# Gated cross-attention with a mixture of experts: the first context's maxima over pairs of banks, its statistics ahead of them, and the split of M in the first loop body

## The chip, the core and the metric

The kernel runs on one core of a Trainium2 chip. The core has a matrix engine (TensorE, PE in the rows; its weight loads are PEld), three engines for elementwise work (VectorE or DVE, ScalarE or ACT, GpSimd or POOL) and a queue (SyncE or SP) that issues most DMAs. Each engine works through its own list of instructions in order and waits at semaphores for the others. Matrix products land in PSUM, which has eight banks of 512 float32 columns; the other engines read them there. The metric is the device time of one execution in microseconds, lower is better.

## The reference

Sixteen batches of 56 query tokens attend, with 16 heads, to 1500 context keys each and to one null key. The result passes through a layer norm and a gate, and then a mixture of eight experts. What the change touches belongs to the attention:

```python
q = xn @ Wq
kv = cn @ Wkv
k, v = jnp.split(kv, 2, axis=-1)
...
sim = jnp.einsum('bhid,bhjd->bhij', q * scale, k)
...
attn = jax.nn.softmax(sim, axis=-1)
out = jnp.einsum('bhij,bhjd->bhid', attn, v)
out = out.transpose(0, 2, 1, 3).reshape(b, n, h * d)
out = out @ Wo
```

## The kernel before

A batch's 16 heads times 56 tokens are 896 query rows, each folded with the key weights so that scores are products of queries (qh, ql, the high and low float16 halves) with the normalised and transposed context (zTh, zTl). The 1500 keys are 12 chunks of 125. For each context the kernel first takes, for every query row, a maximum over keys from the high halves alone. That is 21 products of 128 rows by 500 keys (7 groups of rows times 3 blocks of keys; `NMX` is 21) which land in the two banks of X in turn, and each is reduced on VectorE into one column of `mx4`. The negated maximum (`mneg`) then goes by DMA into row 0 of qh, so that the true scores come out shifted. The 12 chunks of scores follow (`sim`, into the four banks of S), ScalarE's exponentials and copies, VectorE's subtraction of the high half (`sub`), and the products with the context (`pv`, into A).

A `body(b, ...)` on every engine handles context b and, between its pieces, prepares context b + 1 (maxima) and b + 2 (statistics, normalisation, queries). `body(-1)` is the prologue: it has no context of its own and does only context 0's maxima. Each `aux` call on TensorE there does one maximum's product, and after every second one a value step. The 16 value steps multiply Wo with WvT, head by head, into A; ScalarE copies four at a time to M (the tile early, `value_copy`), and eight more steps (L1383) make the null value's row. GpSimd splits M into halves Mh and Ml (L734, L735), which are read when the attention's output is projected, in body 2 and every second one after.

What sets the order is the code of each engine, written out by hand, with waits on counters. In `body(-1)` VectorE does three maxima in slot c = 0, then waits for the second context and the masks, turns 15 masks into columns (`mask_columns`, L974 to L977), takes the second context's 12 statistics (`stats`, L945), and goes on with the other 18 maxima. On TensorE, the product j waits until maximum j - 2 has been read, since X has two banks. The first context's queries lie in S[:, 2:4] until ScalarE has read their high half and null scores and VectorE their low half (L1113). On GpSimd, the split of M comes between `body(-1)` and context 0's null exponent (L561), ahead of all of `body(0)`. On SyncE, the DMA of mneg (L401) stands behind the load of the third context.

Of the kernel before, what the change touches and what calls it, by code (L numbers as in the profile page):

```python
# [5 lines left out]
def gated_cross_attention_moe_kernel(nc, x, ctx, mask, cols, rows, Wq, Wkv, Wo, wr, w1, b1, w2, b2,  # L6
# [50 lines left out]
    with es:  # L57
# [269 lines left out]
        def flags(b):  # L327

            return dict(main=b >= 0, prep=b + 1 < B, znext=b + 2 < B, load=b + 3 < B,
                        tail=b >= 1, b_ge2=b >= 2, y=b >= 2 and b % 2 == 0, t0y=b >= 3 and b % 2 == 1,  # L330
                        prev=b >= 0, wexp=(b >= 0 and b % 2 == 0 and b <= B - 4) or b == B - 3,
                        wload=(b >= 0 and b % 2 == 1 and b < B - 4) or b == B - 4,
                        clear=b == B - 4, residual=b == B - 3, tokens=b == B - 2, dispatch=b == B - 1)

# [15 lines left out]

        Y_BANKS = (A[0:TT, 0, :], A[0:TT, 1, :], X[0:TT, 0, :])
        Y_LAST = (A[0:TT, 1, 0:D], X[0:TT, 0, 0:D])

        block = es.enter_context(nc.Block())

# [137 lines left out]
        def _(pool):  # L493
# [124 lines left out]
            def body(b, p, f):  # L618
                if f["prep"] and f["main"]:
                    if f["tail"]:  # L620
                        wait_ge(pv_done, NC * b)
                        wait_ge(e_done, NC * b)
                    split(b + 1, 1 - p, ZC, split2_done, split2h_done)
                    rows = mbias[:, b + 1, :] if isinstance(b, int) else \
                        mbias[:, :, :].rearrange("p b c -> p (b c)")[:, bass.ds((b + 1) * NC, NC)]
                    pool.tensor_copy(mb[:, 1 - p, :], rows).then_inc(mb_done, 1)
                if f["znext"]:
                    wait_ge(stats_done, b + 3)
                    znorm()
                if f["tail"]:  # L630
                    total(b - 1, 1 - p)
                if f["tokens"]:
                    residual()
                if f["znext"]:
                    wait_ge(split2_done, b + 2)
                    centre(p)
                    wait_ge(zc_done, b + 3)
                    scale()
                if f["wexp"]:
                    split_expert(b)  # L640
                if f["residual"]:
                    ln_tiles(1, 1e-6, 0, TL)
                if f["dispatch"]:
                    scatter()
                if f["tail"]:
                    wait_ge(rb_in, 16 * b)
                    if f["b_ge2"] and p == 1:
                        wait_ge(y_ready, b - 1)
                    normalise(1 - p)
                if f["prep"] and f["main"]:  # L650
                    null_exponent(b + 1, 1 - p)
                if f["tokens"]:
                    tokens()
                    root(1)
                if f["znext"]:
                    if f["main"]:
                        wait_ge(pv_done, NC * b + ZC)
                    else:
                        pool.wait_ge(mask_ready, 2)
                    split(b + 2, p, 0, split1_done)  # L660
# [69 lines left out]

            body(-1, 1, flags(-1))

            pool.wait_ge(m_copied, 4)
            ch.link(pool.tensor_scalar(Mh[:, :, :], M[:, :, :], 1.0, 0.0, ALU.mult, ALU.add))  # L734
            pool.tensor_tensor(Ml[:, :, :], M[:, :, :], Mh[:, :, :], ALU.subtract).then_inc(m_split, 1)  # L735
            null_exponent(0, 0)
            for b in (0, 1):
                body(b, b % 2, flags(b))
# [200 lines left out]
        def _(dve):  # L939
# [3 lines left out]
            def stats(dst, src, n, done):  # L943
                for c in range(n):
                    ins = dve.bn_stats(dst[:, c, :], src[:, c, :])  # L945
                ins.then_inc(done, 1)
# [211 lines left out]
            def body(b, p, f):  # L1158
                nb, np_ = b + 1, 1 - p
                for c in range(NC):  # L1160
                    if f["prep"]:
                        for j in range(3 * c + first(c, p, f), min(3 * c + 3, NMX)):
                            reduce(nb, np_, j)
                    if c == 6 and f["prep"]:
# [50 lines left out]
                                          None, ALU.is_equal).then_inc(sel_done, 1)  # L1215
                    if f["dispatch"] and c == 3:
                        units()
                    if c == 0 and not f["main"]:
                        dve.wait_ge(ld_ctx[1], 16)
                        dve.wait_ge(ld_tail[1], 16)  # L1220
                        mask_columns(slice(1, B), ld_m)
                        stats(st, raw[:, 1], NC, stats_done)
                    if c == (4 if f["znext"] else 2) and f["tail"]:
                        reciprocals(b - 1)
                    if c == NC - 1 and f["y"] and not f["tokens"]:
# [1 line left out]

            dve.wait_ge(wt_copied, 6)
            dve.tensor_scalar(WvT[:, :, 0], WvT[:, :, 0], nv_c, None, ALU.subtract).then_inc(fold_v, 1)
            queries(0, 0, 0, S[:, 2:4, :], early=True)  # L1230
            queries(0, 0, 1, S[:, 2:4, :], early=True)
            for b in (-1, 0, 1):
                body(b, b % 2, flags(b))
            n0, PER = ch.n, 1
# [81 lines left out]
        def _(pe):  # L1316
# [90 lines left out]
            def pv(b, c, p, b_ge1, half):  # L1407

                if c == 0 and half == 0:
                    if b_ge1:  # L1410
                        pe.wait_ge(a_copied, b)
                        pe.wait_ge(a2_copied, b)
                    else:
                        pe.wait_ge(m_copied, 5)
                        pe.wait_ge(m_split, 1)
                k, n = c % PB, 0
                if half == 0:
                    pe.wait_ge(hi_done, NC * b + c + 1)
                for z, q, a in ((zh, Ph, 0), (zh, Ph, 1), (zl, Ph, 0), (zl, Ph, 1), (zh, Pl, 0), (zh, Pl, 1)):
                    if n // 3 == half:  # L1420
                        if n == 4:
                            pe.wait_ge(lo_done, NC * b + c + 1)
                        ins = mm(A[:, a, 0:HR], z[:, p, c, :], q[:, k, a * HR:(a + 1) * HR],  # L1423
                                 start=(c == 0 and n < 2), stop=(c == NC - 1 and n >= 4))
                    n += 1
                if half == 1:
                    ins.then_inc(pv_done, 1)
# [15 lines left out]
            def aux(b, p, c, part, f):  # L1443

                nb, np_ = b + 1, 1 - p
                if c < 7:
                    j = 3 * c + part
                    blk, t = divmod(j, RT)
                    if j == 0:
                        pe.wait_ge(zth_in[np_][0], turned(nb, np_))  # L1450
                        if f["t0y"]:
                            pe.wait_ge(y_done, b - 1)
                        if f["main"]:
                            pe.wait_ge(qlo_done, 2 * nb + 2)
                            pe.wait_ge(null_done, 2 * nb + 2)
                        else:
                            pe.wait_ge(qhi_done, 2)
                    if j >= 2:
                        pe.wait_ge(mx_red, NMX * nb + j - 1)
                    if j == 2 * RT:  # L1460
                        pe.wait_ge(zth_in[np_][1], turned(nb, np_))
                    mm(X[:, j % 2, 0:KB].rearrange("p (c k) -> p c k", k=CK), qh[:, np_, t:R:RT],  # L1462
                       zTh[:, np_, blk * KC:(blk + 1) * KC, 0:CK], start=True, stop=True).then_inc(mx_ready, 1)
                    if not f["main"] and j % 2:
                        value_step(4 + j // 2)
                if c == 7 and not f["main"] and part == 0:
                    value_step(14)
                    value_step(15)
                if c == 7 and part == 1 and not f["main"]:
                    for k in range(16, 16 + NP):  # L1470
                        value_step(k)
                if c == (8 if f["main"] else 10) and part == 2 and f["znext"]:
                    queries(b + 2, p, 0, True)
                    queries(b + 2, p, 1, True)

            def project(b, bank):

                pe.wait_ge(an_done, b)
                for h in range(H):
                    ah, al = (v[:, h, :, :].rearrange("d u n -> d (u n)") for v in (Anh, Anl))  # L1480
                    y = X[0:TT, bank, 0:D]
                    mm(y, ah, Mh[:, h, :], start=(h == 0), stop=False)
                    mm(y, ah, Ml[:, h, :], start=False, stop=False)
                    ins = mm(y, al, Mh[:, h, :], start=False, stop=(h == H - 1))
                ins.then_inc(y_ready, 2)
# [119 lines left out]
            queries(0, 0, 1, False, S[:, 2:4, :])  # L1605
            pe.wait_ge(fold_v, 1)
            pe.wait_ge(ld_wo, 16)
            for k in range(4):
                value_step(k)
            pe.wait_ge(wt_copied, 6)  # L1610

            iterate(pe, body, B - 2)

# [63 lines left out]
```

## Time and profile before

| what | value |
| --- | --- |
| median of 3 runs | 667.12 us (666.53 to 668.57) |
| the profiled execution's own time | 667.61 us |
| its span | 665.1 us |
| TensorE busy | 626.8 us, 94% |
| VectorE busy | 542.4 us, 82% |
| ScalarE busy | 430.9 us, 65% |
| GpSimd busy | 421.5 us, 63% |
| first true scores (L1403) start | 54.97 us |

The span is counted from the first to the last record on the core, so 2.5 us of the execution's own time lie around it. Times in the text are counted from the span's start. A busy share is an average over the whole span: it tells which engine the long, repeating part leans on, but the first 60 us look different and are read from the timelines. The granted clock is that of TensorE, 1.00 at 2.4 GHz and 0.50 at 1.2 GHz.

### The profile page before, as it was taken

The numbers are of one execution on the slowest core, as the hardware profiler recorded it, in microseconds if no ns is written. First come the engines' busy times: TensorE is split into PE (matmuls) and PEld (weight loads), VectorE is DVE, ScalarE is ACT, GpSimd is POOL, SyncE is SP. The second block draws the span as 40 slices with busy tenths as digits, with TensorE's granted clock in tenths as the row PEclk, the third lists the DMA queues.
The fourth block names the chain that finished last, engine by engine and source line by source line (L and its number), as shares of the span: only waits on it lengthen the run. The fifth ranks groups of instructions, "written<-read, shape, count | busy, mean of one in ns | idle before, by whom it ended". The sixth has DMA issues, their size and how long they took to land.

```text
span 665.1 us, 13739 instructions
## 1 busy us (share of the span) xinstructions
PE 626.8 (94%) x4446; PEld 365.2 (55%) x4446; DVE 542.4 (82%) x961; ACT 430.9 (65%) x521; POOL 421.5 (63%) x492
## 2 busy tenths in 40 slices
PE   3978999999899999999999999999999898999995
PEld 3735555556454565456545655565556454464785
DVE  5876989897888989897989798979798877866465
ACT  2405676766577666767676767676867466668754
POOL 7478644888557873686368737865649697536214
PEclk9958999999999999999999999999999999999999
DMA  9337162361718171817182713725280612102212
GB/s 249 56 100 65 31 51 70 71 92 26 83 29 141 28 94 28 127 42 94 28 101 68 68 54 78 91 38 57 59 110 28 143 28 49 28 3 71 60 42 61
DMA packets 84599, 45.60 MB, mean 69 GB/s; under 512 B 67554, under 2 KB 77858, under 8 KB 84570
## 3 DMA queue, kind: packets, MB, share of 16 engines
q1 hardware_dynamic: 83704, 44.35, 39.0%
q0 software_dynamic: 448, 0.80, 0.4%
q8 instruction: 17, 0.28, 0.2%
q10 hardware_dynamic: 418, 0.07, 0.1%
q14 instruction: 12, 0.10, 0.0%
HBM read 29.15 MB, written 2.52 MB: 48 GB/s over the span
## 4 chain that ended last, share of the span: by engine, by line
PE 52%; POOL 17%; DMA 11%; issue 7%; DVE 6%; ACT 3%; SPq 2%; POOLq 1%; DVEq 0%; ACTq 0%
PE S L1403 19%; PE A L1423 18%; PE X L1462 8%; DMA Rb<-r_scratch 3%; POOL An L543 3%; POOL z_lo L539 3%; DMA zTh<-z_hi 3%; DVE PP L1085 3%; DMA S<-Af 2%; POOL z_hi L533 1%; POOL Anh L545 1%; DMA r_scratch<-R 1%; POOL zf L524 1%; POOL zf L519 1%; POOL Anl L546 1%
## 5 line engine op out<-in xcount | busy, mean ns | idle before, releaser
L813 ACT ACTIVATE S<-S,mb 125x896 f32<-125x896 f32 x192 | 187.7, 978 | 166.6 <-PE S L1403 166.6
L1085 DVE TENSOR_TENSOR PP<-S,PP 125x896 f16<-125x896 f32 x192 | 208.2, 1085 | 47.2 <-ACT PP L818 46.5
L1151 DVE TENSOR_REDUCE mx<-X 128x1 f32<-128x500 f32 x336 | 215.5, 671 | 28.8 <-PE X L1462 22.7
L1423 PE MATMUL A<-PP,z_hi 125*128 125x448 f16 x768 | 207.9, 352 | 0.1
L818 ACT ACTIVATE PP<-S 125x896 f16<-125x896 f32 x192 | 175.7, 915 | 5.6
L1462 PE MATMUL X<-zTh,qh 128*128 128x500 f16 x336 | 130.0, 392 | 15.6 <-DVE mx L1151 8.3
L1423 PE MATMUL A<-PP,z_lo 125*128 125x448 f16 x384 | 121.0, 352 | 0.0
L1423 PEld LDWEIGHTS A<-PP,z_hi 125*128 125x128 f16 x768 | 75.0, 98 | 71.4 <-DVE PP L1085 0.6
L1403 PE MATMUL S<-qh,zTh 128*128 128x448 f16 x384 | 104.2, 353 | 2.5 <-DVE PP L1085 2.5
L1403 PE MATMUL S<-qh,zTl 128*128 128x448 f16 x384 | 104.0, 353 | 0.0
L1403 PE MATMUL S<-ql,zTh 128*128 128x448 f16 x384 | 103.9, 352 | 0.0
L543 POOL TENSOR_TENSOR An<-Af,Rb 128x896 f32<-128x896 f32 x16 | 33.3, 2083 | 78.2 <-DMA Rb<-r_scratch 78.1
L1462 PEld LDWEIGHTS X<-zTh,qh 128*128 128x128 f16 x336 | 44.1, 132 | 55.6 <-DVE mx L1151 16.7
L1403 PEld LDWEIGHTS S<-qh,zTl 128*128 128x128 f16 x384 | 37.5, 98 | 35.1
L1403 PEld LDWEIGHTS S<-ql,zTh 128*128 128x128 f16 x384 | 37.2, 97 | 35.5
L1423 PEld LDWEIGHTS A<-PP,z_lo 125*128 125x128 f16 x384 | 37.0, 96 | 32.2
L1403 PEld LDWEIGHTS S<-qh,zTh 128*128 128x128 f16 x384 | 33.9, 98 | 35.3 <-DVE PP L1085 16.7
L539 POOL TENSOR_TENSOR z_lo<-zf,z_hi 125x508 f16<-125x508 f32 (+1 forms) x31 | 50.1, 1617 | 4.6 <-POOL z_hi L533 3.7
L524 POOL TENSOR_TENSOR zf<-zf,rs 125x1536 f32<-125x1536 f32 x15 | 41.3, 2752 | 2.2 <-POOL zf L519 1.8
L519 POOL TENSOR_TENSOR zf<-raw,mu 125x1536 f32<-125x1536 f32 x15 | 41.3, 2752 | 0.2
L508 POOL TENSOR_TENSOR rs<-tmp,mhalf 125x12 f32<-125x12 f32 x15 | 34.1, 2274 | 2.3 <-POOL tmp L507 1.8
L1144 DVE BATCH_NORM_STATS2 st<-raw 125x6 f32<-125x128 f32 x168 | 34.8, 277 | 0.0
(255 smaller groups left out, 867.9 us busy)
## 6 DMA issues: line engine op xcount, KB each, us to landing
raw<-ctx_dram SPq DMA_DIRECT2D x14, 750.0 KB
Rb<-r_scratch SPq DMA_DIRECT2D x16, 448.0 KB, 3.6
wst<-in_w_dram SPq DMA_DIRECT2D x16, 256.0 KB
w<-in_w_dram SPq DMA_DIRECT2D x8, 256.0 KB
raw<-ctx_dram SPq DMA_DIRECT2D x2, 672.0 KB
early<-in_Wkv_dram SPq DMA_DIRECT2D x2, 512.0 KB, 8.7
xs_scratch<-Wo_s SPq DMA_DIRECT2D x1, 784.0 KB, 5.8
ys_scratch<-raw SPq DMA_DIRECT2D x3, 224.0 KB, 2.5
```

The source lines that it names most:

```text
L519: ins = pool.tensor_tensor(zf[:, :, :], raw[:, p], wide(mu[:, :]), ALU.subtract)
L524: ch.link(pool.tensor_tensor(zf[:, :, :], zf[:, :, :], wide(rs[:, :]), ALU.mult))
L539: pool.tensor_tensor(lo, z, hi, ALU.subtract).then_inc(done, 1)
L543: ch.link(pool.tensor_tensor(An[:, :, :], Af[:, :].rearrange("d (h n) -> d h n", n=NQ), Rb[:, :].rearrange("d (h n) -> d h n", n=NQ), ALU. ...
L813: act.activation(s, s, ACT.Exp, bias=mb[:, p, c:c + 1]).then_inc(e_done, 1)
L818: act.activation(Ph[:, c % PB, :].rearrange("p (a r) -> p a r", a=2), scores_of(c), ACT.Copy).then_inc(hi_done, 1)
L1085: dve.tensor_tensor(Pl[:, k, :].rearrange("p (a r) -> p a r", a=2), S[0:CK, 2 * (c % 2):2 * (c % 2) + 2, 0:HR], Ph[:, k, :].rearrange("p ( ...
L1144: ins = dve.bn_stats(st[:, k, :], raw[:, p, k, :])
L1151: dve.reduce_max(mx4[:, np_].rearrange("q k t -> q (k t)")[:, j:j + 1], X[:, j % 2, 0:KB], AX).then_inc(mx_red, 1)
L1403: ins = mm(S[:, 2 * (c % 2) + a, 0:HR], z[:, p, c, :], q[:, p, a * HR:(a + 1) * HR], start=(n == 0), stop=(n == 2))
L1423: ins = mm(A[:, a, 0:HR], z[:, p, c, :], q[:, k, a * HR:(a + 1) * HR], start=(c == 0 and n < 2), stop=(c == NC - 1 and n >= 4))
L1462: mm(X[:, j % 2, 0:KB].rearrange("p (c k) -> p c k", k=CK), qh[:, np_, t:R:RT], zTh[:, np_, blk * KC:(blk + 1) * KC, 0:CK], start=True, st ...
```

## The change

Three things move. First, context 0's maxima leave `body(-1)` and stand in loops of their own ahead of it. They go by pairs: `PAIRS` has ten pairs of products and a single one, and `MAX_BANKS` has three pairs of banks, X, S[:, 0:2] and S[:, 2:4], which take turns. VectorE reads both banks of a pair with one instruction. TensorE's pair i waits until pair i - 3 has been read, from the fourth on, and the third pair waits for the readers of the queries in S[:, 2:4]. Two value steps follow each of the first eight pairs, where one followed every second product; the four value steps ahead of the first product are gone from there. Second, VectorE's statistics of context 1 and the masks of contexts 1 to 15 come before the low halves of the queries and before every maximum. Third, GpSimd's split of M moves into `body(0)`, behind the split of the first expert, and the wait for it moves from context 0's first `pv` to `project`.

```diff
+        MAX_BANKS = (X, S[:, 0:2], S[:, 2:4])
+        PAIRS = [range(j, min(j + 2, NMX)) for j in range(0, NMX, 2)]
...
+                if f["msplit"]:
+                    pool.wait_ge(m_copied, 4)
+                    ch.link(pool.tensor_scalar(Mh[:, :, :], M[:, :, :], 1.0, 0.0, ALU.mult, ALU.add))
+                    pool.tensor_tensor(Ml[:, :, :], M[:, :, :], Mh[:, :, :], ALU.subtract).then_inc(m_split, 1)
...
-            pool.wait_ge(m_copied, 4)
-            ch.link(pool.tensor_scalar(Mh[:, :, :], M[:, :, :], 1.0, 0.0, ALU.mult, ALU.add))
-            pool.tensor_tensor(Ml[:, :, :], M[:, :, :], Mh[:, :, :], ALU.subtract).then_inc(m_split, 1)
...
-                    if f["prep"]:
+                    if f["prep"] and f["main"]:
                         for j in range(3 * c + first(c, p, f), min(3 * c + 3, NMX)):
                             reduce(nb, np_, j)
...
-                    if c == 0 and not f["main"]:
-                        dve.wait_ge(ld_ctx[1], 16)
-                        dve.wait_ge(ld_tail[1], 16)
-                        mask_columns(slice(1, B), ld_m)
-                        stats(st, raw[:, 1], NC, stats_done)
...
+            dve.wait_ge(zc_done, 1)
+            dve.wait_ge(ld_ctx[1], 16)
+            dve.wait_ge(ld_tail[1], 16)
+            stats(st, raw[:, 1], NC, stats_done)
+            mask_columns(slice(1, B), ld_m)
             queries(0, 0, 0, S[:, 2:4, :], early=True)
             queries(0, 0, 1, S[:, 2:4, :], early=True)
+            for i, js in enumerate(PAIRS):
+                dve.wait_ge(mx_ready, js[-1] + 1)
+                dve.tensor_reduce(mx4[:, 0].rearrange("q k t -> q (k t)")[:, js[0]:js[-1] + 1],
+                                  MAX_BANKS[i % 3][:, 0:len(js), 0:KB], AX, ALU.max).then_inc(mx_red, len(js))
...
                         pe.wait_ge(m_copied, 5)
-                        pe.wait_ge(m_split, 1)
...
-                    if not f["main"] and j % 2:
-                        value_step(4 + j // 2)
...
                 pe.wait_ge(an_done, b)
+                pe.wait_ge(m_split, 1)
...
-            for k in range(4):
+            pe.wait_ge(wt_copied, 6)
+            pe.wait_ge(zth_in[0][0], 16)
+            pe.wait_ge(qhi_done, 2)
+            steps = 0
+            for i, js in enumerate(PAIRS):
+                if i == 2:
+                    pe.wait_ge(qlo_done, 2)
+                    pe.wait_ge(null_done, 2)
+                if i >= 3:
+                    pe.wait_ge(mx_red, js[0] - 4)
+                if 2 * RT in js:
+                    pe.wait_ge(zth_in[0][1], 16)
+                for n, j in enumerate(js):
+                    blk, t = divmod(j, RT)
+                    ins = mm(MAX_BANKS[i % 3][:, n, 0:KB].rearrange("p (c k) -> p c k", k=CK), qh[:, 0, t:R:RT],
+                             zTh[:, 0, blk * KC:(blk + 1) * KC, 0:CK], start=True, stop=True)
+                ins.then_inc(mx_ready, len(js))
+                for k in range(steps, min(steps + 2, 16)):
+                    value_step(k)
+                steps = min(steps + 2, 16)
+            for k in range(16, 16 + NP):
                 value_step(k)
```

VectorE around the first maxima, before. WvT is the fold of the null value, st the statistics, ql the queries' low half, mx a maximum:

```order
L1229 TENSOR_SCALAR WvT<-WvT,cols_s 128x8
L1113 SCALAR_TENSOR_TENSOR ql<-S,rowmask,qh 128x448 x2
L1151 TENSOR_REDUCE mx<-X 128x1 x3
L974 CAST maskf<-mask_s 125x180
L975 TENSOR_SCALAR mbias<-maskf 125x180
L976 TENSOR_SCALAR mbias<-mbias 125x180
L977 TENSOR_SCALAR mcol<-maskf 125x180
L945 BN_STATS st<-raw 125x6 x12
L1151 TENSOR_REDUCE mx<-X 128x1 x18
L1169 TENSOR_REDUCE mneg<-mx 128x7
```

The same place now:

```order
L1228 TENSOR_SCALAR WvT<-WvT,cols_s 128x8
L949 BN_STATS st<-raw 125x6 x12
L978 CAST maskf<-mask_s 125x180
L979 TENSOR_SCALAR mbias<-maskf 125x180
L980 TENSOR_SCALAR mbias<-mbias 125x180
L981 TENSOR_SCALAR mcol<-maskf 125x180
L1117 SCALAR_TENSOR_TENSOR ql<-S,rowmask,qh 128x448 x2
L1238 TENSOR_REDUCE mx<-X 128x2
L1238 TENSOR_REDUCE mx<-S 128x2 x2
L1238 TENSOR_REDUCE mx<-X 128x2
```

Statistics and masks have moved from inside the maxima to ahead of the low halves, and each reduction writes two columns, from X and from two parts of S in turn.

TensorE behind the first context's queries, before (A takes the value steps):

```order
L1347 MATMUL A<-Wo_s,WvT 128x128 x4
L1462 MATMUL X<-zTh,qh 128x500 x2
L1347 MATMUL A<-Wo_s,WvT 128x128
L1462 MATMUL X<-zTh,qh 128x500 x2
L1347 MATMUL A<-Wo_s,WvT 128x128
```

And now:

```order
L1619 MATMUL X<-zTh,qh 128x500 x2
L1355 MATMUL A<-Wo_s,WvT 128x128 x2
L1619 MATMUL S<-zTh,qh 128x500 x2
L1355 MATMUL A<-Wo_s,WvT 128x128 x2
L1619 MATMUL S<-zTh,qh 128x500 x2
L1355 MATMUL A<-Wo_s,WvT 128x128 x2
```

The products start without four value steps ahead of them, and two value steps stand between pairs, which land in three places in turn.

GpSimd from the end of `body(-1)` on, before (t is the null exponent's argument):

```order
L539 TENSOR_TENSOR z_lo<-zf,z_hi 125x8x127
L734 TENSOR_SCALAR Mh<-early 128x2048
L735 TENSOR_TENSOR Ml<-early,Mh 128x2048
L561 TENSOR_TENSOR t<-mneg,mx 128x7
L531 COPY z_hi<-mcol 125x4
```

And now, at the end of `body(0)` (wa takes the expert's halves):

```order
L576 CAST wa<-wst 128x1024
L577 TENSOR_TENSOR wa<-wst,wa 128x1024
L650 TENSOR_SCALAR Mh<-early 128x2048
L651 TENSOR_TENSOR Ml<-early,Mh 128x2048
L564 TENSOR_TENSOR t<-mneg,mx 128x7
```

The split of M has moved behind the first expert's split, ahead of the next context's null exponent.

## Rows read from the trace of the kernel before

**Rows 1.** The page: busy times, granted clock in 40 slices, the maxima's group (mean in ns).

```profile
PE 626.8 (94%) x4446; PEld 365.2 (55%) x4446; DVE 542.4 (82%) x961; ACT 430.9 (65%) x521; POOL 421.5 (63%) x492
...
PEclk9958999999999999999999999999999999999999
...
L1151 DVE TENSOR_REDUCE mx<-X 128x1 f32<-128x500 f32 x336 | 215.5, 671 | 28.8 <-PE X L1462 22.7
```

**Rows 2.** The chain that ended last, 28 to 65 us: start, duration, what.

```profile
29.88 1.28 DVE ql L1113 x2
...
32.85 0.26 DVE maskf L974
...
33.96 2.32 DVE st L945 x12
...
38.27 0.97 PE X L1462 x2
...
50.70 1.15 PE A L1347 x4
51.85 3.28 PE A L1383 x16
55.13 1.15 PE S L1403 x6
```

**Rows 3.** Timeline of TensorE: start, duration, instruction, idle time before it and its releaser.

```profile
28.51 1.16 PE L1347 MATMUL A<-Wo_s,WvT 64*128 64x128 f32 x8
29.59 0.63 PE L1462 MATMUL X<-zTh,qh 128*128 128x500 f16 x2
30.16 0.48 PE L1347 MATMUL A<-Wo_s,WvT 64*128 64x128 f32 x2
...
36.92 0.63 PE L1462 MATMUL X<-zTh,qh 128*128 128x500 f16 x1 [3.34 <-DVE mx L1151]
...
54.97 0.54 PE L1403 MATMUL S<-qh,zTh 128*128 128x448 f16 x2
```

**Rows 4.** Windows: length, busy times by engine, granted clock, DMA share, GB/s.

```profile
30.60:34.00 3.40, 1.66 (x6) 0.69 (x5) 3.30 (x9) 0.24 (x1) 0.00 (x0) 1.00 0.34 77
33.60:36.90 3.30, 0.00 (x0) 0.00 (x0) 3.27 (x16) 0.00 (x0) 0.42 (x2) 0.58 0.43 122
40.00:46.80 6.80, 6.80 (x17) 3.06 (x17) 5.07 (x9) 0.61 (x2) 6.58 (x4) 0.50 0.26 104
58.40:61.80 3.40, 1.81 (x10) 0.75 (x9) 2.33 (x3) 3.37 (x8) 3.04 (x9) 1.00 0.00 0
...
55.00:56.00 1.00, 1.00 (x8) 0.54 (x6) 0.00 (x0) 0.00 (x0) 1.00 (x1) 1.00 1.10 212
46.00:47.00 1.00, 1.00 (x4) 0.62 (x4) 0.92 (x2) 0.21 (x1) 0.87 (x2) 0.50 0.06 27
```

**Rows 5.** Timeline of VectorE, columns as in group 3.

```profile
27.95 0.23 DVE L1229 TENSOR_SCALAR WvT<-WvT,cols_s 128x8 f32<-128x8 f32 x1 [0.72 <-ACT WvT L776]
...
40.56 1.26 DVE L1151 TENSOR_REDUCE mx<-X 128x1 f32<-128x500 f32 x2 [0.43 <-PE X L1462]
```

**Rows 6.** Tile S on VectorE, 70 to 83 us: durations in ns, least, median and most.

```profile
L1085 DVE TENSOR_TENSOR PP<-S,PP x4: 1080/1082/1082, 71.2 to 79.9; 125x896 f16<-125x896 f32 x4
```

**Rows 7.** DMAs: mneg's from issue to landing, and the null row's in 36 to 48 us.

```profile
DMA to landing us min/median/max: 2.8/2.8/2.8
...
mx<-nullrow SPq DMA_DIRECT2D x1, 3.5 KB, 3.5
```

**Rows 8.** Timeline of GpSimd, columns as in group 3.

```profile
52.57 1.90 POOL L734 TENSOR_SCALAR Mh<-early 128x2048 f16<-128x2048 f32 x1 [2.32 <-ACT early L825]
54.55 4.08 POOL L735 TENSOR_TENSOR Ml<-early,Mh 128x2048 f16<-128x2048 f32 x1
...
60.97 0.22 POOL L500 TENSOR_TENSOR tmp<-st 125x12 f32<-125x12 f32 x1
...
83.24 0.21 POOL L561 TENSOR_TENSOR t<-mneg,mx 128x7 f32<-128x7 f16 x1 [5.46 <-DVE mneg L1169]
```

More of the change, by code:

```diff
@@ L330, in flags @@
                         tail=b >= 1, b_ge2=b >= 2, y=b >= 2 and b % 2 == 0, t0y=b >= 3 and b % 2 == 1,
-                        prev=b >= 0, wexp=(b >= 0 and b % 2 == 0 and b <= B - 4) or b == B - 3,
+                        prev=b >= 0, msplit=b == 0, wexp=(b >= 0 and b % 2 == 0 and b <= B - 4) or b == B - 3,
                         wload=(b >= 0 and b % 2 == 1 and b < B - 4) or b == B - 4,
@@ L1445, in aux @@
                 nb, np_ = b + 1, 1 - p
-                if c < 7:
+                if c < 7 and f["main"]:
                     j = 3 * c + part
@@ L1452, in aux @@
                             pe.wait_ge(y_done, b - 1)
[L1453 to L1457, printed above, removed]
+                        pe.wait_ge(qlo_done, 2 * nb + 2)
+                        pe.wait_ge(null_done, 2 * nb + 2)
                     if j >= 2:
@@ L1463, in aux @@
                        zTh[:, np_, blk * KC:(blk + 1) * KC, 0:CK], start=True, stop=True).then_inc(mx_ready, 1)
-                    if not f["main"] and j % 2:
-                        value_step(4 + j // 2)
[L1466 to L1471, printed above, removed]
                 if c == (8 if f["main"] else 10) and part == 2 and f["znext"]:
@@ L1607, in _ @@
             pe.wait_ge(ld_wo, 16)
-            for k in range(4):
+            pe.wait_ge(wt_copied, 6)
[19 more added lines that the diff above has]
+            for k in range(16, 16 + NP):
                 value_step(k)
-            pe.wait_ge(wt_copied, 6)
             iterate(pe, body, B - 2)
```

## The prediction, on record before the changed kernel was run

> **What bounds the kernel now.** I read the page first, then the chain of waits, then TensorE's and VectorE's timelines around 28 to 65 us. The page says that TensorE is busy for 94% of the span and that its granted clock falls to about half in two of the forty slices, the third and fourth [rows 1]. So from about 65 us on the kernel is a TensorE pipeline that repeats, nothing in the change touches it, and whatever is saved ahead of it should come off the end one for one. The stage that the change rewrites lies ahead: it ends when the first scores (L1403) start at 54.97 us. The chain [rows 2] shows what sets that time: the queries' low halves on VectorE, two maxima, four mask steps and 12 statistics on VectorE, one more maximum, and then from 36.92 us nothing but TensorE, L1462 and L1347 in turn, then L1383, then the scores.
>
> The TensorE timeline says why it is TensorE from there on [rows 3]. It stands idle for 3.34 us ahead of 36.92, because X has two banks and VectorE spends that time on masks and statistics. The windows name the second reason [rows 4]: the granted clock is 1.00 until 34.0 and 0.58 on average over the idle stretch from 33.6 to 36.9, so it fell to its lower level (1.2 GHz) with TensorE idle, and it is back at 1.00 (2.4 GHz) only at 55. Between 40.0 and 46.8 TensorE is busy for all 6.8 us, at 0.50. At that clock two maxima's matmuls take 0.97 us [rows 2] and a value step follows them; VectorE needs 1.26 us for its two maxima and then waits 0.43 for TensorE [rows 5], so a period is 1.69 us.
>
> **Part 1, statistics and masks go ahead.** They leave the middle of the maxima and run right after the fold of WvT, which ends at 28.18 us. The fold starts at 27.95 and lasts 0.23 [rows 5]. The four mask steps run from 32.85 to 33.96, 1.11 us, the 12 statistics behind them 2.32 [rows 2]. VectorE had waited for ScalarE's null scores from 28.18 to 29.88, so 1.70 of this is free. Now: 28.18 + 2.32 + 1.11 = 31.6, then the two low halves 1.28 [rows 2] = 32.9 us for the first maximum, where it was 31.16. Cost 1.7 us, repaid by no interruption later. GpSimd takes up these statistics at 30.5 where it could at 36.28, 5.8 us sooner, nearly as much as the rest gains, so the next context's first half is not late.
>
> **Part 2, pairs of banks.** 21 reductions become ten of 1000 elements and one of 500. No row shows one of 1000. From 500 elements (671 ns on average [rows 1]) and the subtraction of 896, which reads PSUM too (1082 ns [rows 6]), the slope is 1.04 ns per element, so 1000 last 1.19 us; consecutive ones overlap by about 0.08 (two took 1.26 [rows 5] where 2 x 0.67 is 1.34), so each takes 1.11. Bounds: at best twice the bare slope of 500, 1.04; at worst two single ones, 2 x 0.59 = 1.18. Ten of 1.11 plus 0.59 is 11.7 us: the last maximum ends at 44.6 (43.9 to 45.3). The Trainium skill (VectorE: DVE Perf Modes, the section on the TRN2 errata) prices an instruction that reads PSUM at 120 cycles plus its elements at 0.96 GHz; that is 1.17 us for 1000 as an estimate, and the last maximum would end 0.6 us later. The trace disagrees for 500 elements, 0.59 us from one start to the next where the page's sum is 0.65, so I stay with the row.
>
> This needs TensorE to keep the pace. At 2.4 GHz a pair costs 0.57 (29.59 to 30.16) and two value steps 0.54 (eight records in 1.08 from 28.51 to 29.59) [rows 3]: 1.11 us, equal to VectorE's, and three pairs of banks give TensorE two pairs of lead. At 1.2 GHz a pair is 0.97 + 1.15 = 2.12 us [rows 2], and TensorE is the bound again.
>
> **Part 3, what follows the last maximum.** The negated maximum (L1169) and its DMA into qh: before, they were hidden, since the last maximum ended at about 51.4 and the DMA lands 2.8 us after its issue [rows 7], while L1383 kept TensorE busy for 3.28 us from 51.85 on [rows 2]. Now it is the path: the negated maximum at 44.6, its DMA issued at 44.8, landed at 47.6, scores at 47.7. A landing beside other traffic took 3.5 us [rows 7], and the next context's load is still moving at a tail of 27 GB/s from 46 to 47 us [rows 4], so up to 48.4. TensorE's last pairs have no value steps; the last matmul waits for the eighth pair's maximum and runs at 41.8; the eight steps of L1383 then take between half of 3.28 us and all of it, and TensorE idles from about 44.5 (43.6 to 45.3) to 47.7. Gain in the start of the scores: 54.97 - 47.7 = **7.3 us**.
>
> **Part 4, the clock at the scores.** That idle stretch of some 3.2 us is new and is as long as the one in which the clock fell before (3.34 us). I expect the lower clock there. Six score matmuls took 1.15 us at 2.4 GHz [rows 2], so 2.3 at 1.2: **1.15 us back**, on the path because ScalarE's first exponential waits for them. The queries and second scores behind them would double too. ScalarE has the first exponential, its copy and four steps for the queries to do ahead of the second exponential, so I count nothing for them and leave 0.3 to the range. Before, the clock rose as soon as dense work (L1383) had run, and I expect the same here.
>
> **Part 5, the split of M.** L734 and L735, 1.90 + 4.08 us on GpSimd, move behind the expert's split in body 0 [rows 8]. Ahead of them GpSimd gains: it starts context 2 when its statistics are ready. Its data land about 47 us [rows 4], statistics to 49.5, then the steps from L500 to the expert's split last what they did from 60.97 to 77.78 (83.24 less 5.46 of waiting), 16.8 us, so 66.3; the split of M ends at 72.3. GpSimd's next step waits for VectorE's second negated maximum and came at 83.24 [rows 8], in the new time at 77.1. Cover 4.8 us, cost nothing; without any cover it would be 6.0. Mh and Ml are read first in body 2, the wait on them that moved to project costs nothing. The moved pieces now run beside VectorE's busiest stage. VectorE's four subtractions from 71.2 to 79.9 us took 1080 to 1082 ns, the first with GpSimd busy and the last with it idle (from 77.78 on) [rows 6]. The Trainium skill (GPSIMD Engine Reference, Key points) says that GpSimd shares SBUF interfaces with VectorE and contends with some of its forms, those with two SBUF inputs among them. By that rule the moved 6.0 us could slow what VectorE does beside them; by the row it is nothing, and the sum goes by the row.
>
> **The sum.** 7.3 - 1.15 = 6.1 us off the profiled execution, 667.61 to 661.5. The runs' median is 0.5 lower, so the forecast is **661.0 us**.
>
> **Rivals.**
> 1. The clock never falls. For: from 58.4 to 61.8 TensorE is busy 1.81 of 3.4 us and the clock stays at 1.00 [rows 4]. Against: the new idle stretch is nearly empty. It gives 667.12 - 7.3 = 659.8.
> 2. The clock falls already in the first gap. TensorE does two pairs and four value steps to about 31.3 and can't go on before the low halves are read at 32.9, since the third pair's banks hold the queries: 1.6 us idle. Before the clock fell TensorE had been busy for 1.66 us in 30.6 to 34.0 [rows 4]; in the like stretch mine has some 2 us, part of it value steps that use 64 of the 128 rows [rows 3], so the gap could still bring the clock down. Then pairs 4 to 7 take 2.12 each from 35.1 to 43.6, three without value steps and VectorE behind them end at 47.4, scores at 50.5 and at 1.2 GHz: 4.5 - 1.2 = 3.3 us gain, 663.8.
> 3. Slower: the clock falls as above and stays low into the dense stage. The trace has it low from about 34.5 to 55, 20.5 us, with TensorE busy to the full in 40.0 to 46.8 [rows 4]. Each microsecond of dense work at 1.2 GHz costs half of one. 7.3 us are used up after 14.6 us; 20.5 cost 10.2, so 670.0. Against: it came back within L1383 and held through the scores.
> 4. The change does nothing for the end, because a later wait is set by something else, such as GpSimd. The 5.46 us that GpSimd waits ahead of 83.24 [rows 8] speak against it. It gives 667.
>
> **Chances.** Forecast 0.44, rival 1 0.17, rival 2 0.30, rival 3 0.04, rival 4 0.05. The range takes rival 1 and rival 2 with the bounds of the pair's price (0.7 either way) and the landing (0.7): 659.0 to 664.8. A measurement tells about 0.3%, 2.0 us, from no change; faster (under 665.1) has 0.88, same 0.07 (rival 4 and the end of rival 2), slower 0.05.
>
> **What would show it.** First maximum at 32.9 us, starts of the reductions 1.11 apart with no wait for TensorE; the last ends near 44.6; the scores begin near 47.7, released by the DMA; the granted clock is 1.00 to 45 and 0.50 for some 3 us from 48; GpSimd waits for VectorE ahead of the second null exponent. If reductions wait for TensorE after 35 us, rival 2 holds. I am wrong altogether if 1000 elements cost well over 1.18, or the time before the pipeline doesn't pass through to the end.

## The result, and the profile after

| | before | after |
| --- | --- | --- |
| median of 22 executions each | 667.07 us | 664.55 us |
| range of the executions | 663.6 to 671.3 | 660.4 to 669.2 |
| ratio, with 95% interval | | 0.9959 (0.9941 to 0.9976) |
| the profiled execution's own time | 667.61 us | 662.34 us |
| its span | 665.1 us | 659.9 us |

The change makes the kernel faster by 0.4%: 2.7 us by the ratio, 1.6 to 3.9 by its interval. 6.1 were forecast. The profiled execution gained 5.3 us. That difference is what the experiments are about: the profiled execution went almost as predicted, and many others did not go like it.

First the profiled execution. The timeline of TensorE, which answers to [rows 3], with the same columns:

```profile
29.41 0.61 PE L1619 MATMUL X<-zTh,qh 128*128 128x500 f16 x2 [0.91 <-ACT qh L841]
...
32.74 0.64 PE L1619 MATMUL S<-zTh,qh 128*128 128x500 f16 x2 [0.88 <-DVE ql L1117]
...
47.50 0.93 PE L1411 MATMUL S<-qh,zTh 128*128 128x448 f16 x2 [3.75 <-DMA qh<-mneg]
...
55.43 0.54 PE L1430 MATMUL A<-PP,z_hi 125*128 125x448 f16 x2
```

The scores start at 47.50 where 54.97 stood, and a DMA releases them. TensorE is idle for 0.91 us ahead of the first pair, for 0.88 ahead of the third, and for 3.75 ahead of the scores. VectorE, which answers to [rows 5], keeps one rhythm:

```profile
28.08 2.41 DVE L949 BATCH_NORM_STATS2 st<-raw 125x6 f32<-125x128 f32 x12
...
32.60 1.19 DVE L1238 TENSOR_REDUCE mx<-X 128x2 f32<-128x1000 f32 x1
33.71 2.29 DVE L1238 TENSOR_REDUCE mx<-S 128x2 f32<-128x1000 f32 x2
...
44.36 0.20 DVE L1173 TENSOR_REDUCE mneg<-mx 128x7 f16<-128x28 f32 x1
```

A reduction of 1000 elements lasts 1.19 us and starts 1.11 after the one before, and none waits for TensorE. The windows, as in [rows 4], show the clock high over the whole stage, falling within 47 to 48, and low once more late in the repeating part:

```profile
33.00:44.00 11.00, 10.29 (x57) 6.34 (x55) 11.00 (x11) 1.88 (x4) 10.61 (x6) 1.00 0.45 131
...
47.00:48.00 1.00, 0.50 (x2) 0.28 (x3) 0.82 (x5) 0.00 (x0) 0.07 (x1) 0.76 0.92 153
48.00:49.00 1.00, 1.00 (x5) 0.32 (x4) 1.00 (x7) 0.00 (x0) 0.00 (x0) 0.50 1.06 197
...
51.00:52.00 1.00, 1.00 (x28) 0.80 (x26) 0.07 (x1) 1.00 (x3) 0.69 (x4) 1.00 0.00 0
...
549.30:552.70 3.40, 3.40 (x10) 1.35 (x9) 2.35 (x4) 0.14 (x1) 1.31 (x2) 0.50 0.45 83
```

GpSimd, which answers to [rows 8], splits M in body 0 and still waits for VectorE afterwards:

```profile
68.44 4.08 POOL L651 TENSOR_TENSOR Ml<-early,Mh 128x2048 f16<-128x2048 f32 x1
...
76.90 0.21 POOL L564 TENSOR_TENSOR t<-mneg,mx 128x7 f32<-128x7 f16 x1 [4.38 <-DVE mneg L1173]
```

At the first product with the context (L1430, L1423 before) the gain is 6.34 us. This is the line of the kernel before that belongs to it:

```profile
61.77 0.54 PE L1423 MATMUL A<-PP,z_hi 125*128 125x448 f16 x2
```

The gain is 6.1 us still in body 14; there the low stretch at 549 us takes 1.3 of it, and 5.2 are left at the end of the span.

### The profile page after: what moved, and what is told of

Same layout as the page of the kernel before. It is cut to its first block, busy times and chain, and to the rows that moved or that the text cites. A ratio compares the mean times of both kernels' runs of the same rounds, so it can differ in the third digit from the quotient of the medians.

```text
span 659.9 us, 13741 instructions
## 1 busy us (share of the span) xinstructions
PE 621.0 (94%) x4446; PEld 362.2 (55%) x4446; DVE 540.9 (82%) x951; ACT 431.1 (65%) x521; POOL 421.6 (64%) x492
## 4 chain that ended last, share of the span: by engine, by line
PE 51%; POOL 17%; DMA 11%; issue 7%; DVE 6%; ACT 3%; SPq 2%; POOLq 1%; DVEq 0%; ACTq 0%
PE S L1411 19%; PE A L1430 18%; PE X L1466 7%; DMA Rb<-r_scratch 3%; POOL An L546 3%; DMA zTh<-z_hi 3%; POOL z_lo L542 3%; DVE PP L1089 2%; DMA S<-Af 2%; POOL z_hi L536 1%; POOL Anh L548 1%; DMA r_scratch<-R 1%; POOL zf L527 1%; POOL zf L522 1%; POOL Anl L549 1%
## 5 line engine op out<-in xcount | busy, mean ns | idle before, releaser
L1155 DVE TENSOR_REDUCE mx<-X 128x1 f32<-128x500 f32 x315 | 202.2, 670 | 26.4 <-PE X L1466 20.3
L1430 PE MATMUL A<-PP,z_hi 125*128 125x448 f16 x768 | 208.6, 353 | 0.1
L1466 PE MATMUL X<-zTh,qh 128*128 128x500 f16 x315 | 120.0, 381 | 11.0 <-DMA zTh<-z_hi 6.3
L1430 PE MATMUL A<-PP,z_lo 125*128 125x448 f16 x384 | 121.4, 353 | 0.0
L1430 PEld LDWEIGHTS A<-PP,z_hi 125*128 125x128 f16 x768 | 75.1, 98 | 71.7 <-DVE PP L1089 0.6
L1466 PEld LDWEIGHTS X<-zTh,qh 128*128 128x128 f16 x315 | 41.5, 132 | 47.5 <-DVE mx L1155 10.3
L1430 PEld LDWEIGHTS A<-PP,z_lo 125*128 125x128 f16 x384 | 37.2, 97 | 32.4 <-issue 0.4
```

The lines of the kernel that those rows point to most:

```text
L1155: dve.reduce_max(mx4[:, np_].rearrange("q k t -> q (k t)")[:, j:j + 1], X[:, j % 2, 0:KB], AX).then_inc(mx_red, 1)
```

## Experiments

In every table below the ratio is to executions of the kernel before that ran beside it, with its 95% interval. It is not the quotient of the two medians: for the small groups the two differ by up to 0.0024, as much as most of the variants differ among themselves. "Low" counts executions whose mean granted clock was 0.981 or less, which is 25 us or more at the lower clock (0.019 x 660 us, twice). The kernel before runs at 0.969 to 0.983.

The mean counts low stretches wherever they lie, so "low" is a rough sign of the one that matters here. Two of the single executions reported below, again4 and again5 of the changed kernel, show it. In again4 the clock was low from 17.5 to 27.7 us, ahead of the stage of the change, and it is the fastest execution of this kernel, 659.16 us with a mean of 0.986. In again5 the clock was low from 28.5 to 49.0, within that stage: 665.06 us with 0.980. The granted clocks in 40 slices, again4 first:

```profile
PEclk9699999999999999999999999999999999999998
```

```profile
PEclk9759999999999999999999999999999999999999
```

A fall of the clock within this stage, ahead of the scores, is called the early fall below. The profiled executions of warm_scores and lead4 have it with mean clocks of 0.985 and 0.984, and are not counted as low.

**The changed kernel again.** The same code, 12 executions; four more single ones, again2 to again5, ran at other times, each with a profile.

> The changed kernel once more, unchanged. The profiled execution of it went as the prediction's steps say (scores at 47.5 us, 5.3 us less in all), but the median of 22 executions gained only 2.5 us. Theory T (TensorE's clock decides the rest): in a second profiled execution the clock falls at other places or for longer, the mean granted clock of the executions spreads from 0.97 to 1.00, and the time follows it. Rival R (something else, such as DMA landings or GpSimd, differs between executions): the clock's low stretches are like those of the first profile, and the time still spreads by 8 us. T expects a median near 664.5 with low stretches in the first 60 us or in bodies 12 to 15.

> The changed kernel, one more look for an execution in which the clock falls in the first gap. If it does: pairs behind the fall 2.1 us apart, scores at 50 to 52 us. If not: scores near 47.7, as in the five looks before.

It gave 663.36 us, ratio 0.9957 (0.9925 to 0.9988), 5 of 12 low; its executions range from 660.2 to 668.4. All executions of this kernel in the study make 38: 18 are low, with a median of 666.6 us, and 20 are above, with a median of 661.9. Mean clock and time correlate with -0.77. But the clock is not all: the 20 above 0.981 range from 659.2 to 666.7 us too. The single ones took 659.84 (clock 0.996), 662.89 (0.991), 659.16 (0.986) and 665.06 us (0.980). With the two profiled above they make six profiles, of which I had expected about every second to show an early fall; one does. In the other five the scores start from 47.3 to 48.6. The one that does is again5. Its TensorE timeline:

```profile
29.03 1.02 PE L1619 MATMUL X<-zTh,qh 128*128 128x500 f16 x2 [0.91 <-ACT qh L841]
29.98 1.22 PE L1355 MATMUL A<-Wo_s,WvT 64*128 64x128 f32 x4
31.13 1.04 PE L1619 MATMUL S<-zTh,qh 128*128 128x500 f16 x2
...
48.08 2.34 PE L1391 MATMUL A<-Wo_s,nvrep 128*112 128x128 f32 x16
53.17 0.55 PE L1411 MATMUL S<-qh,zTh 128*128 128x448 f16 x2 [2.75 <-DMA qh<-mneg]
```

and its windows:

```profile
28.00:29.00 1.00, 0.12 (x5) 0.01 (x2) 1.00 (x7) 1.00 (x3) 0.00 (x0) 0.73 0.05 10
34.00:48.00 14.00, 14.00 (x40) 7.44 (x40) 8.55 (x8) 1.88 (x4) 9.73 (x6) 0.50 0.38 119
```

The clock fell in the 0.91 us ahead of the first pair, the same idle time that left it at 1.00 in the profile above, and not at 33 to 35 us as I had expected. Pairs with value steps then start 2.12 us apart, and VectorE waits for them:

```profile
38.65 1.20 DVE L1238 TENSOR_REDUCE mx<-S 128x2 f32<-128x1000 f32 x1 [0.93 <-PE S L1619]
```

The scores start at 53.17, 1.8 us sooner than before instead of 7.5, and 1.8 is the gain at L1430 too. TensorE is busy for the whole 14 us and the clock doesn't come back in them.

**Work in the idle times.** Matmuls whose result nobody reads keep TensorE busy where it would wait; nothing else changes, and VectorE's part stays as it is.

```diff
+            def warm(n, bank):
+                for i in range(n):
+                    mm(A[:, bank, 0:HR], Gh[:, i % H, :], xTh[:, 0:HR], start=True, stop=True)
...
+            pe.wait_ge(xt_copied, 2)        # warm_gap, warm_both, warm_first
+            warm(4, 0)
             steps = 0
...
                 if i == 2:
+                    warm(7, 1)              # warm_gap, warm_both, warm_third
...
             for k in range(16, 16 + NP):
                 value_step(k)
+            pe.wait_ge(m_copied, 4)         # warm_scores, warm_both
+            warm(17, 1)
```

Ahead of the scores alone, and in all three places:

> The changed kernel with 17 extra matmuls of 448 columns into an idle bank of A between L1391 and the first scores, about 3.2 us of work in a stretch that is idle for 3.75 us. T: the clock holds through the scores, which take 1.15 us and not 2.3; profiled time 1.1 to 1.3 us less than the changed kernel in a like execution, median 1 to 2 us less. R: no difference.

> As warm_scores, and with 4 more such matmuls ahead of the first pair (0.9 us idle there) and 7 ahead of the third pair (0.9 to 1.5 us idle). T, in the form that in many executions the clock falls already in this first gap (rival 2 of the prediction, 3.3 us gained instead of 6.1): the spread shrinks and the median falls to about 660, 6 to 7 us under the kernel before. If the first gap is harmless: the same as warm_scores.

In both of the first gaps, in the first alone, and in the third pair's alone:

> The changed kernel with the 11 extra matmuls in the two gaps ahead of the first and the third pair alone, none before the scores. If the fall in the first gap (half of the executions of the changed kernel had a mean granted clock of 0.981 or less, with a median of 666.8 against 662.1 of the others) is what kept the median down: nearly all of warm_both's gain, median 661 to 662.5, mean clocks above 0.982. If both gaps have to be filled: 664.

> The changed kernel with the 4 extra matmuls ahead of the first pair alone, where TensorE is idle for 0.9 us. again5 showed the clock falling at 28.5 us, right there, and the pairs then 2.12 us apart from the first on. If this gap is the cause: the gain of warm_gap, ratio 0.989 to 0.991, no mean clock under 0.982. If the gap ahead of the third pair is: as the changed kernel, ratio 0.996, half of the mean clocks under 0.982.

> The changed kernel with the 7 extra matmuls ahead of the third pair alone (0.9 to 1.6 us idle). My rival 2 named this gap. If it was right about the place: ratio 0.989 to 0.991; if again5 shows the usual place: ratio 0.996. If each gap brings the clock down at some executions, both kernels come out between, about 0.993.

| extra work ahead of | median us | ratio | low |
| --- | --- | --- | --- |
| nothing (again) | 663.36 | 0.9957 (0.9925 to 0.9988) | 5 of 12 |
| the scores | 666.1 | 0.9977 (0.9949 to 1.0005) | 4 of 12 |
| first pair, third pair, scores | 661.0 | 0.9889 (0.9849 to 0.9928) | 0 of 7 |
| first pair, third pair | 660.87 | 0.9894 (0.9869 to 0.9918) | 0 of 6 |
| first pair | 663.41 | 0.9941 (0.991 to 0.9973) | 5 of 10 |
| third pair | 658.78 | 0.9905 (0.9874 to 0.9936) | 0 of 6 |

Work ahead of the scores alone shows no gain, where 1 to 2 us were expected. Its own profile shows why; window and timeline:

```profile
33.00:34.00 1.00, 1.00 (x6) 0.49 (x5) 1.00 (x2) 0.00 (x0) 1.00 (x1) 0.74 0.36 92
...
52.05 0.55 PE L1411 MATMUL S<-qh,zTh 128*128 128x448 f16 x2 [0.29 <-DMA qh<-mneg]
```

The third pair starts at 32.22 there, after 1.49 us of idle time, and the clock fell about 33.5. None of the 12 executions has a mean clock above 0.988, so such a fall may have been in most of them. With work ahead of the first pair only, the clock fell at 32.8, as the third pair's gap ended, and stayed low for 17 us:

```profile
32.75 1.04 PE L1626 MATMUL S<-zTh,qh 128*128 128x500 f16 x2 [0.94 <-DVE ql L1117]
...
34.00:49.00 15.00, 15.00 (x46) 8.58 (x47) 10.35 (x10) 1.88 (x4) 10.08 (x6) 0.50 0.36 115
```

With the third pair's gap filled alone:

```profile
28.00:47.00 19.00, 14.43 (x76) 8.53 (x76) 16.03 (x30) 3.73 (x8) 15.08 (x19) 1.00 0.49 126
...
47.53 0.86 PE L1411 MATMUL S<-qh,zTh 128*128 128x448 f16 x2 [4.21 <-DMA qh<-mneg]
```

So work ahead of the third pair takes most of the loss away: 0.9905 with it, 0.9959 for the change alone, and the two intervals don't meet. Over all kernels with this gap filled, 1 of 45 executions is low; of those with it open and otherwise the changed kernel's order, 27 of 60 are (18 of 38, 4 of 12, 5 of 10). The profiles are fewer and say the same: with the gap filled none of six has the clock low between the third pair and 46 us, with it open three of eight have. Filling the first pair's gap alone leaves 5 of 10 low. That this gap is harmless isn't shown, since in again5 the clock fell in it.

The gap ahead of the scores is no term that the medians can measure: with and without work in it, 0.9889 and 0.9894, with intervals of some 0.003 to 0.004 either way, where 1.1 us would be 0.0017. The profile shows it. In warm_both the clock is high at the scores, and they are all but as early as in the changed kernel (47.63 for 47.50), but L1430 comes 0.98 us sooner:

```profile
47.63 0.55 PE L1411 MATMUL S<-qh,zTh 128*128 128x448 f16 x2 [1.44 <-DMA qh<-mneg]
...
54.45 0.54 PE L1430 MATMUL A<-PP,z_hi 125*128 125x448 f16 x2
```

**The clock alone, on the kernel before.** Eighteen such matmuls ahead of product 3, in its 3.34 us of idle time; X keeps its two banks.

```diff
+                    if j == 3 and not f["main"]:
+                        pe.wait_ge(m_copied, 1)
+                        warm(18, 0)
```

> The kernel before with 18 extra matmuls of 448 columns into bank 0 of A ahead of the fourth maximum's product, in the 3.34 us for which TensorE stood idle. Everything else stands as before. T: the clock holds (or falls for less), the 17 remaining products and value steps run at VectorE's pace of about 1.2 us per two and L1383 in 1.9 instead of 3.3, so the scores start 5 to 6 us sooner: about 661 to 662, most of what the change gained, from the clock alone. Rival (the gain is the fused reductions and the moved statistics): 0 to 1 us.

664.35 us, ratio 0.996 (0.9935 to 0.9985), 1 of 12 low: as much as the whole change. In this stage of its profile the clock is low only from 32.1 to 35.5. Timelines of VectorE and TensorE, VectorE first:

```profile
37.55 11.64 DVE L1151 TENSOR_REDUCE mx<-X 128x1 f32<-128x500 f32 x18 [1.25 <-PE X L1465]
...
52.75 0.55 PE L1403 MATMUL S<-qh,zTh 128*128 128x448 f16 x2 [1.70 <-DMA qh<-mneg]
```

The scores come at 52.75, 2.2 us sooner, where I had expected 5 to 6: the 18 reductions take 11.64 us, they start late because of the interruption, and I had left out the DMA of mneg. L1383 ends at 51.05, and TensorE then waits 1.70 us for that DMA, which the slow L1383 had hidden. The statistics' place and the clock are thus two different gains, and the change has the first in every execution and the second only in some.

**Filling the gaps with work that is there.** The four value steps that the change took from ahead of the first pair go back (lead4); or also six steps stand behind the second pair and the null value's steps among the later ones (fill); or lead4 with seven extra matmuls ahead of the third pair (lead4_warm).

```diff
+            for k in range(4):
+                value_step(k)
-            steps = 0
+            steps = 4
...
-                for k in range(steps, min(steps + 2, 16)):
+                more = (2, 6, 2, 2, 1, 1, 1, 1, 1, 1, 2)[i]      # fill
+                for k in range(steps, steps + more):
```

> The changed kernel with no extra work, but its own value steps put where TensorE is idle: four ahead of the first pair, six behind the second pair (ahead of the wait for the low halves), two behind the third and fourth, one of the null value's eight steps behind each later pair. If the fall of the clock in the first gap is what costs: mean clocks above 0.982 and a median of 661 to 662, as with the extra matmuls. Rival: the later pairs, now with less work each (0.42 + 0.24 us in 1.1), let the clock fall there instead, and nothing is gained over the changed kernel (663.5 to 664.5).

> The changed kernel with one part undone: four value steps stand ahead of the first pair again, as in the kernel before, and the pairs carry the other twelve. No extra work. If the gap ahead of the first pair is the cause, this alone gives 0.990 to 0.992, with the first pair at most 0.2 us later; if it is the third's, 0.996.

> lead4 with the 7 extra matmuls ahead of the third pair. Both gaps filled, one of them with work that has to be done anyway: as warm_gap, ratio 0.989, median 660.5 to 661, the best of these with the least extra work.

| | median us | ratio | low |
| --- | --- | --- | --- |
| lead4 | 662.39 | 0.9917 (0.9883 to 0.9951) | 1 of 7 |
| fill | 661.65 | 0.9925 (0.9898 to 0.9952) | 2 of 12 |
| lead4_warm | 661.32 | 0.993 (0.9904 to 0.9956) | 1 of 10 |

By their ratios all three lie between the changed kernel (0.9957, 0.9959) and those with extra matmuls in both gaps (0.9889, 0.9894), and their intervals overlap with either side. Two of the expectations missed. lead4_warm has both gaps filled and was to be the best with 0.989; why it isn't stays open. lead4 leaves the third pair's gap open and was to give 0.996 if that gap counts, but it gave 0.9917 with 1 of 7 low, so an open gap there does not bring as many low executions in every order of the work. In lead4 the third pair's gap is still there, 0.96 us up to 33.35, and its profile has the clock low from 35.0 to 45.3, with scores at 49.94:

```profile
35.00:36.00 1.00, 1.00 (x5) 0.85 (x4) 1.00 (x2) 0.00 (x0) 0.92 (x2) 0.52 0.27 48
```

**Parts 2 and 5 undone.** Both on top of the kernel with both gaps filled, to keep the early fall of the clock out of it. One reads each bank with its own reduction, the other puts the split of M back ahead of context 0's null exponent.

```diff
-                dve.tensor_reduce(mx4[...][:, js[0]:js[-1] + 1],
-                                  MAX_BANKS[i % 3][:, 0:len(js), 0:KB], AX, ALU.max).then_inc(mx_red, len(js))
+                for n, j in enumerate(js):
+                    dve.reduce_max(mx4[...][:, j:j + 1], MAX_BANKS[i % 3][:, n, 0:KB], AX).then_inc(mx_red, 1)
```

> warm_gap (660.9 median), but with 21 single reductions in the same three pairs of banks in place of ten double ones and one. By the rows 21 x 0.59 + 0.2 = 12.4 us against the 11.7 of the pairs: last maximum and scores 0.75 us later, median 661.5. If the fusing itself were the gain: 2 us or more slower.

> warm_gap with the split of M back ahead of context 0's null exponent on GpSimd, as before the change (its wait stays in project). The split of M would run from 44.4 to 50.4 and put off context 1's second half and context 2's normalisation by 6 us. By my Part 5 GpSimd has cover for it: same as warm_gap within 0.5 us. Rival: its late second half makes TensorE wait in body 0, 1 us or more slower.

Single reductions: 661.83 us, ratio 0.9928 (0.9892 to 0.9964), beside 0.9894 with pairs. In the profiles the first reduction and the negated maximum, first of the single ones, then of the pairs:

```profile
32.55 1.25 DVE L1239 TENSOR_REDUCE mx<-X 128x1 f32<-128x500 f32 x2
...
44.96 0.20 DVE L1173 TENSOR_REDUCE mneg<-mx 128x7 f16<-128x28 f32 x1
```

```profile
32.98 1.19 DVE L1238 TENSOR_REDUCE mx<-X 128x2 f32<-128x1000 f32 x1
...
44.74 0.20 DVE L1173 TENSOR_REDUCE mneg<-mx 128x7 f16<-128x28 f32 x1
```

12.41 us against 11.76: fusing two banks into one instruction is worth 0.65 us of VectorE's time. As time of the kernel it isn't resolved: the intervals overlap, and in these two profiles the scores start at 48.74 with single reductions and at 49.07 with pairs, because the DMA of mneg landed later in the second. The split put back: 660.71 us, 0.9894 (0.986 to 0.9929), no difference that these runs resolve. GpSimd's wait grows from 4.20 us in the kernel with both gaps filled to 8.57, by most of the 6.0 that were taken out of its way:

```profile
77.96 0.21 POOL L564 TENSOR_TENSOR t<-mneg,mx 128x7 f32<-128x7 f16 x1 [8.57 <-DVE mneg L1176]
```

## Why the prediction was right and wrong

The direction was right, and the time, 664.55, lies inside the range. The size was not: 2.7 us instead of 6.1.

- **Part 1** held for VectorE: first maximum at 32.60 for 32.9.
- **Part 2** held in the profile: 1.11 us from one reduction to the next, the negated maximum at 44.36 for 44.6. The estimate by the Trainium skill (VectorE: DVE Perf Modes, the section on the TRN2 errata), 1.17, is near the 1.19 that one reduction lasts; the spacing that makes the sum is 1.11. The prediction had set the estimate for 500 elements, 0.65, against a spacing of 0.59, where one such reduction lasts 0.67. The condition of this part, that TensorE keeps the pace, is where the executions part (below).
- **Part 3** held: the DMA of mneg releases the scores, which start at 47.50 for 47.7, and TensorE idles for 3.75 us where 3.2 were forecast. The landing varies more than the 0.7 us allowed for it: the first one took 2.8 us in this profile and 4.1 in that of warm_gap.
- **Part 4** held in place and size in the profiled execution: low for over 3 us at the scores, and the gain shrinks from 7.47 us at the scores to 6.34 at L1430, 1.13 for 1.15, and in warm_both, with the clock high there, nothing is lost between the two. As a term of the median it can't be confirmed, since filling this gap changed nothing that these runs resolve.
- **Part 5** held: GpSimd waits 4.38 us behind the split for 4.8, and putting the split back changes nothing that shows, 0.9894 in either place. What VectorE does beside the split reads PSUM: maxima, and subtractions of 1.08 us as elsewhere. The contention that the Trainium skill (GPSIMD Engine Reference, Key points) names is for other forms, among them those with two SBUF inputs, and no run here shows these beside the split.
- **Rival 3** fell: in no profile did a low stretch around the scores reach more than 5 us past their start. Rival 4 fell: 6.3 us at L1430 are 6.1 in body 14.

The step that failed is "The sum", with the chances behind it: it took 7.3 us off for the start of the scores as if TensorE kept Part 2's pace of 1.11 us a pair, the clock high through all of them, in every execution. Where the clock fell early, the pairs with value steps came 2.12 us apart and the scores 1.8 us sooner (again5), not 7.3. Forecast and rival 1, both with this condition, had 0.61 together. Rival 2, with 0.30, named the place that warm_first and warm_third then singled out, the third pair's idle time; but I set it against the forecast as a choice between two kernels, while it is a choice made anew in each execution. About half of the 38 are low, and the time lies between the two groups' medians. That the mechanism is otherwise the forecast's is shown by filling the gap: with work ahead of the third pair the ratio 0.9905 is a gain of 6.3 us (4.3 to 8.4), where the sum has 6.1. That the measured time lies inside the range is owed to rival 2, which stretched the range upward.

Of the readings, one is off without an effect on the sum: of the two slices in which the clock is said to fall to about half, the fourth has 0.8. Two sizes in rival 2 were off as well. The idle time ahead of the third pair is 0.88 us in the profile and not 1.6 (1.49 in that of warm_scores), and the first pair starts at 29.41: the value steps that had filled the wait for qh were taken away, and I had left that gap of 0.91 out. In one profile the clock fell there, with the pairs that carry value steps 2.12 us apart and scores at 53.17 where rival 2 had 50.5. And rival 2's price was a gain of 3.3 us, where the low group's median is only 0.5 under the kernel before. The fall at 28.5 explains a gain of 1.8; again5 itself ended 2.0 under the median of the kernel before.

What takes the rest in the low group has no profile, but others show a part of it. The prediction let all that is saved ahead come off the end one for one. In two profiles a stretch of 3.4 us at the lower clock in the repeating part took some of it: 1.3 us at 549 us here, and 1.7 at 164 us in again3, where the gain falls from 5.2 to 3.5. Executions with a mean clock under that of again5 must have low stretches beyond its own. What starts them wasn't tried.

What the change brings without the clock follows from before_warm and warm_gap: 0.996 and 0.9894, the clock high through most of the pairs in both, make 0.0066 or 4.4 us, by the two intervals 2 to 7 (the two ran at different times). The scores of before_warm and warm_third start 5.2 us apart, 52.75 and 47.53, and their first products with the context 4.2, 59.56 and 55.39. VectorE's timelines tell where nearly all of the 5.2 come from: the interruption of the maxima costs 4.7 us, the fused reductions save 0.65, TensorE's waits for one of two banks at every fourth reduction some 0.8, and 1.1 go back because the first maximum comes later. These are readings; only the fused reductions were run by themselves.

## What to carry to other kernels

Where a saving depends on the granted clock staying high across a short idle time of TensorE, the forecast is a mixture over executions and one profile shows only one of them: read the mean clock of every execution before taking a profile as typical, and then where in the profiles the low stretches lie, since not every one costs. When work is moved away from ahead of a wait, look at what gap it leaves; here four value steps covered 0.91 us, and filling a gap of that size further on was worth 0.0054 in the ratio, 3.6 us. The version to keep is the changed kernel with TensorE busy ahead of the third pair: seven extra matmuls there give 0.9905, where the change alone gives 0.9959, and in both gaps 0.9894.

## What the runs showed of the hardware

- The clock fell in some executions and not in others of the same code, around idle times of TensorE of 0.91 to 1.49 us: at 28.5 us within the gap, at 32.8, 33.5 and 35.0 us up to 1.7 us behind its end. That the falls from 32.8 on belong to the third pair's gap is what the filled kernels say, not the single trace; for the one at 28.5 there is only its trace.
- Once low it stayed low with TensorE shown busy for all of 14 and 15 us, in 500-column products mixed with float32 value steps that use 64 rows, while at the scores it was back after 3.4 us in seven profiles and after 6.8 in four.
- Executions of one kernel differ by 8 us, more than the change is worth. The mean granted clock explains a part: it correlates with the time by -0.77 over the 38 executions of the changed kernel and by -0.50 over 82 of the kernel before. With single reductions and both gaps filled, all clocks between 0.989 and 0.993, the times still range from 660.7 to 665.1 us.
